# The fourth byte sum of the last stage on Pool, in one instruction

**Profile.** The page is one execution under the profiler, slowest core; times in us unless marked ns, Lnnn a source line. Parts: engine busy times, 40 slices in busy tenths (PEclk is TensorE's granted clock), DMA queues, the critical chain, the costliest instruction groups (busy, mean ns, idle before and its releaser), DMA issues.

```text
span 556.4 us, 9404 instructions; the slowest of 8 cores (551.8 to 556.4 us)
## 1 busy us (share of the span) xinstructions
PE 531.3 (95%) x3213; PEld 269.1 (48%) x3228; DVE 390.1 (70%) x579; ACT 292.6 (53%) x357; POOL 110.7 (20%) x115
## 2 busy tenths in 40 slices
PE   4788999999999998999999999999999999999997
PEld 0366776777444443444444444444444444444443
DVE  5788888875699955558887698897647373553733
ACT  3668899998634798977877777322110202010100
POOL 6000000000100086777881000001100101010100
PEclk9799999999999999999999999999999999999999
DMA  7999999959869998911312965139664637353511
GB/s 199 193 251 311 317 300 297 302 166 307 286 228 312 326 335 291 320 35 59 143 75 77 302 222 170 63 90 212 187 191 77 180 90 184 124 103 126 102 77 75
DMA packets 21918, 107.17 MB, mean 193 GB/s; under 512 B 3014, under 2 KB 3014, under 8 KB 14576
## 3 DMA queue, kind: packets, MB, share of 16 engines
q1 hardware_dynamic: 15844, 86.79, 48.6%
q0 software_dynamic: 5728, 19.69, 15.5%
q10 hardware_dynamic: 300, 0.09, 0.1%
HBM read 92.19 MB, written 16.78 MB: 196 GB/s over the span
## 4 chain that ended last, share of the span: by engine, by line
PE 77%; DVE 6%; DMA 5%; ACT 5%; DVEq 4%; issue 4%; SPq 0%; ACTq 0%
PE pX L1482 10%; PE pY L1482 9%; PE pW L1482 7%; PE pW L1319 7%; PE pQ L1482 6%; PE pY L1295 6%; PE pX L1433 5%; PE pY L1433 5%; PE pQ L1419 4%; PE pW L1433 3%; PE pQ L1433 3%; PE pY L1419 3%; PE pW L1419 3%; DMA kr<-w 3%; PE pX L1419 2%
## 5 line engine op out<-in xcount | busy, mean ns | idle before, releaser
L631 POOL DMA_DIRECT2D xr<-scr_yw x16 | 13.7, 854 | 210.9 <-ACT xr L851 210.5
L1319 PE MATMUL pW<-woT,yT 128*128 128x512 bf16 x225 | 51.0, 379 | 1.6 <-ACT yws L723 0.6
L961 DVE TENSOR_TENSOR u<-xn,gm 128x1024 bf16<-128x1024 f16 x80 | 49.5, 685 | 0.3 <-issue 0.2
L851 ACT ACTIVATE xr<-xr,sb,sa 128x1024 f32<-128x1024 f32 x16 | 19.8, 1241 | 42.3 <-DMA xr<-x 42.3
L1295 PE MATMUL pY<-PP,u 128*128 128x128 bf16 x640 | 39.7, 223 | 0.9 <-ACT yT L716 0.9
L1295 PEld LDWEIGHTS pY<-PP,u 128*128 128x128 bf16 x640 | 37.4, 100 | 1.2 <-issue 0.9
L1319 PEld LDWEIGHTS pW<-woT,yT 128*128 128x128 bf16 x240 | 22.7, 98 | 25.5 <-issue 0.5
L588 POOL DMA_DIRECT2D scr_yw<-yws x16 | 9.5, 594 | 126.8 <-ACT yws L723 126.8
L845 ACT ACTIVATE fold<-pW 128x512 f32<-128x512 f32 x4 | 2.4, 597 | 53.8 <-PE pW L1482 53.8
L845 ACT ACTIVATE fold<-pQ 128x512 f32<-128x512 f32 x4 | 2.4, 597 | 52.6 <-PE pQ L1482 52.6
L1419 PE MATMUL pQ<-xT,w1q 128*128 128x512 f16 x128 | 28.9, 379 | 0.6 <-DVE w1q L1043 0.6
(11 more groups left out here) (219 smaller groups left out, 1117.9 us busy)
## 6 DMA issues: line engine op xcount, KB each, us to landing
p<-w SPq DMA_DIRECT2D x16, 1024.0 KB, 6.5
g<-w SPq DMA_DIRECT2D x15, 1024.0 KB, 10.3
kr<-w SPq DMA_DIRECT2D x14, 1024.0 KB, 13.7
gx<-x SPq DMA_DIRECT2D x16, 512.0 KB, 7.9
scr_yw<-yws POOLq DMA_DIRECT2D x16, 512.0 KB, 9.0
xr<-x SPq DMA_DIRECT2D x16, 512.0 KB, 3.9
xr<-scr_yw POOLq DMA_DIRECT2D x16, 512.0 KB, 6.0
out<-xr SPq DMA_DIRECT2D x15, 512.0 KB, 2.9
```

Source lines behind the costliest of these rows:

```text
L631: gp.dma_start(xr[i][:, :], scr_yw.ap()[e * 128:(e + 1) * 128, :], accum_op=ALU.add).then_inc(d_acc[i], 16)
L851: ac.activation(xr[i][:, :], xr[i][:, :], AF.Identity, bias=sb[:, e:e + 1], scale=sa[:, e:e + 1]).then_inc(s_xs, 1)
L961: dv.tensor_tensor(u[c % 2][k][:, :], xn[c % 4][:, :], gm[k][:, :], ALU.mult)
L1319: inst = te.matmul(pO[i][:, hf * 512:(hf + 1) * 512], yT[i % 2][:, b * 128:(b + 1) * 128], woT[:, q:q + 512], start=(b == 0), stop=(b == 7))
```

**Starting point.**

| what | value |
|---|---|
| median of the runs | 557.84 us |
| profiled execution | 557.91 us, span 556.4 us |
| PE, DVE, ACT, Pool busy | 95%, 70%, 53%, 20% |
| `bs[1]` on DVE | starts at 356.81 us, 8.68 us |
| `bs[2]` on DVE | starts at 366.73 us, 8.68 us |
| PE's wait for the fold of L1205 | 0.6 us |

**Reference program.**

```python
xn = _layernorm(x, axis=-1)
x = x + _L0_attn_ref(xn, ...) + _L0_ffn_ref(xn, W1, b1, W2, b2)
# _L0_attn_ref: xn + W_out * (diagonal state space scan of layernorm(xn))
def _L0_ffn_ref(x, W1, b1, W2, b2):
    def _ternary(w):
        scale = jnp.maximum(jnp.mean(jnp.abs(w)), 1e-08)
        w_t = jnp.clip(jnp.round(w / scale), -1.0, 1.0)
        return w + jax.lax.stop_gradient(w_t - w)
    h = jnp.einsum('bsd,fd->bsf', x, _ternary(W1)) + b1
    h = jax.nn.gelu(h, approximate=False)
    return jnp.einsum('bsf,df->bsd', h, _ternary(W2)) + b2
```

**Modification.** Pool, after its waits for the stored projections and ahead of the 16 transfers, waits for the first three byte sums and makes the fourth in one instruction. VectorE no longer makes it. The semaphore counts are as they were.

```diff
                 for i in range(2):
                     gp.wait_ge(d_yw[i], 16 * 8)
 
+                gp.wait_ge(s_bs, 3)
+                gp.tensor_tensor(halves_of(bs[2], 512)[:, :, :], w2h[:, 1, 0, :, :],
+                                 halves_of(bs[1], 512)[:, :, :], ALU.subtract,
+                                 saturate=False).then_inc(s_bs, 1)
+
                 def add_projection(e):
...
                 dv.wait_ge(s_mm1, 2 * NF)
                 a_sum_4(0)
-                b_sum(bs3[2], w2h[:, 1, 0, :, :], bs3[1], ALU.subtract).then_inc(s_bs, 1)
                 for q in range(NQ):
                     quad(q)
```

**Effect.** Run time went up by 1.0%.

The changed kernel takes 563.01 us (median of 4), the kernel before 558.06 (three of its four times lie between 556.76 and 558.28, the fourth is 614.01): ratio 1.0104, 95% interval [1.0087, 1.012]. Executions in which the cores of one die ran at a lower clock and some per cent longer, as in the 614.01 us, are left out of this and every later ratio, and of the one trace that fell in such an execution only the cores of the other die are read. The profiled execution took 563.25 us, its slowest core a span of 561.7.

A forecast was written before the change was run, and what follows sets the result against it. The prediction took TensorE to bound the last stage, with products back to back. It added 7.5 us, for the second quad's late product and containing the 4 us loss, to 557.8, giving 565.3 us, range 561 to 569.5.

The forecast's parts named there:

- Nothing to gain: First quad, last stage: taking the 8.68 us sum off VectorE releases two folds earlier, worth at most 0.6 us of TensorE wait.
- Pool's sum ends too late for its reader: First quad: Pool's sum ends near 384.5, TensorE wants it near 379.7 and had it at 380.37; 4 us lost.
- the stretching: During Pool's sum of 17.6 or about 16 us, three VectorE sums of 16-bit activations should add 1 to 3 us.
- Transfers behind the sum: Projection transfers issue after Pool's sum; second quad's product needing the activation sum starts 6.5 to 8.5 us late, first loss included.
- No later payback: Later quads: VectorE and Pool have slack, so the loss is neither regained nor repeated.
- The way to 557.5 us: Strongest opposite case: Pool's cost per column falls in one long instruction, transfers land in 4 us, TensorE loses only folds' gain.

**Why the prediction was right, and what in it was off.**

The main cause of the 5 to 6 us: Pool issues the transfers that add the projection onto the residual tiles, and it takes them in program order. They now stand behind a sum of 15.79 us, so the second one left at about 380.8 us and not at 375.36. VectorE's residual adds wait for it, the activation sum of the second quad comes after those adds in VectorE's order, and TensorE waits 3.56 us for that sum (2.06 to 4.07 us over the cores), where it hadn't waited, and then has 1.68 us of slow matmuls. Of 6.6 us lost on the slowest core from the third product of the first quad on, 5.4 come this way, and 1.2 from a wait for Pool's sum itself. With the sum left on VectorE and the transfers alone held back as long, the kernel took 564.7 us, ratio 1.0125, and 6.0 us were lost from the same product on; with the changed kernel's activation sum made ahead of the residual adds, the ratio was 1.0017, against 1.0104 for the change.

- **Nothing to gain: right.** The prediction put the gain of an earlier release of the folds at 0.6 us at most. The 8.68 us sum on VectorE was hidden behind TensorE's products. On the slowest core before, TensorE waited 0.55 us for the folds behind it, on core 5 0.37 us, and on the other six next to nothing; after the change those folds were done 5 us ahead of need. (The product that they release is the sixth of the quad, not the fifth as the prediction counts; its sum doesn't hang on that.)
- **Pool's sum ends too late for its reader: right, but mis-sized.** 4 us were forecast, from a sum of about 19 us that VectorE's 16-bit sums would stretch by 1 to 3. It took 15.79 us, 1.93 ns a column (before, the 512-column sums took 1.09 us, 2.13 ns a column), and delayed the seventh product by 1.22 us on the slowest core. The failed step is the stretching: VectorE's sum that started inside Pool's was long, not Pool's. Its bf16 sum of 375.76 took 5.34 us in place of 1.22 and ended 1.1 us after Pool's; over the eight cores this sum took 2.67 to 5.34 us and Pool's always 15.78 or 15.79. In the kernel before, too, it is the later starter that is long: Pool's 2.07 us sum of 201.88 us, from which the prediction took the stretching, began inside a 16-bit sum of VectorE that ran from 201.13 to 203.00 us. Whether the 15.79 us hold a short wait of Pool for a VectorE sum that had started 0.05 us before it, the trace doesn't show. The Trainium skill, "SBUF — State Buffer", section "SBUF: two separate sides", says of the SBUF ports that VectorE and GpSimd share that whichever starts first holds them for its whole instruction, also against a VectorE instruction with two SBUF inputs; the trace agrees, with 5.34 us for the sum of two SBUF tiles and 0.69 us for the adds with one input in PSUM that ran at 368 to 375 us, inside Pool's instruction.
- **Transfers behind the sum: right, and the larger part.** The product of the second quad that reads the late activation sum was forecast 6.5 to 8.5 us late, the wait for Pool's sum included. From the third product of the first quad on it was 4.95 us late (1.22 and 3.73); the forecast was too high because the sum, and with it the second issue, was put some 3 us too late, counted from the same product. The 8.1 us from that issue to VectorE's take-up at 388.92 matched the 8.4 us of before, and the 4.1 us from there to the activation sum's start came out as 4.07.
- **Not foreseen: the clock.** After TensorE's wait of 3.56 us, 16 matmuls took 5.30 us in place of 3.62, at a granted clock of 0.74 and then 0.60: another 1.68 us. Five of the eight cores show it, after waits of 3.49 us and more, and three don't, after 3.25 us and less. In the slow stretch the weight loads are 0.43 us apart (395.71, 396.14, 396.57), in the fast one 0.216 (3.45 us for 16). The Trainium skill, "TensorE: Matmul & The Clock Gate", Part 1, gives 426.7 and 215.7 ns for 512 columns at 1.2 and 2.4 GHz; the trace agrees.
- **No later payback: right.** From the product behind the slow one on, both kernels need 162.2 us to the end.
- **The way to 557.5 us: half of it came.** It asked for a Pool that is faster by the column in one long instruction, which it was, and for transfers that land in 4 us, which took 8.1.

So the forecast of 565.3 us against a measured 563.01 had the right path, but the lateness in it, 7.5 us, was 4.95, from a Pool time that was too large, and the clock's 1.68 us were not in the sum. Two terms were off in opposite senses, and a part of the agreement is luck. Together they made 6.6 us; the spans differ by 5.3 because the profiled core came to the first quad 1.3 us sooner than before, and why it did stays open.

**What to carry to other kernels.**

An instruction moved to another engine can cost more than its own time: it stands ahead of all that this engine issues later, transfers too. So list what comes behind it in program order, follow each item to the engine that sets the end, and look there whether a wait would start. What the move can gain is read first, from the time that engine waited for the old place: here 0.55 us at most. Where such a wait starts, the order on the waiting engine can mend it: with the activation sum made ahead of the residual adds, the same late transfers left a ratio of 1.0017 in place of 1.0104.

**What the runs showed of the hardware that was not expected.**

- The shared access to SBUF fell on VectorE: a bf16 sum that started inside Pool's 15.79 us instruction was shown as busy for 5.34 us on core 5 and 2.67 us on core 4, and ended about 1.1 us after Pool's on both, while Pool's took 15.78 or 15.79 us on every core. In the profile such a blocked instruction looks like work, not like a wait. It cost nothing here, since VectorE then waited for the transfers in any case.
- A wait of TensorE cost half as much again through the clock: 3.56 us waited and 1.68 us of slow matmuls. With the transfers alone held back, waits of 3.80 to 5.00 us were followed by slow matmuls on every core, 16 in 4.89 to 6.46 us in place of 3.62, and not in step with the wait (4.89 us after 4.79, 6.27 us after 3.80). With the transfers held back one product less, waits of 0.55 to 1.91 us left the matmuls at full speed.
- Pool's cost per column fell with length, from 2.13 ns in 512 columns (2.05 by the 1.05 us from one start to the next, at 206.21 and 207.26 us in the kernel before) to 1.93 ns in 8192.
